# Down scale rows issued by ScalarE and ahead, and gate and up zero points added in the rotary layer

**Profile.** One profiled execution on the slowest core, in us unless ns is written; L12 is line 12 of the kernel. 1 busy time (PEld: TensorE's weight loads), 2 busy tenths in 40 slices (PEclk: granted clock), 3 DMA queues, 4 the chain that ended last, 5 costly groups with the idle time before them and its releaser, 6 DMA issues.

```text
span 416.5 us, 4748 instructions; the slowest of 8 cores (408.9 to 416.5 us)
## 1 busy us (share of the span) xinstructions
PE 334.1 (80%) x1535; PEld 216.4 (52%) x1535; DVE 216.2 (52%) x635; ACT 124.9 (30%) x339; POOL 104.9 (25%) x130
## 2 busy tenths in 40 slices
PE   0798897967939957976778899999998799538994
PEld 0597656644525534543434455555554467327772
DVE  6647470657524605625356433344541868664764
ACT  3443212240322420430200121111223268205562
POOL 2334050022312303302100312111111368302553
PEclk9999599898997986996989999999998999957999
DMA  7999979636779897896954698977775556000000
GB/s 202 255 313 339 322 195 201 159 101 145 154 256 227 187 282 139 238 285 130 226 154 153 205 229 236 326 218 234 206 232 144 156 168 216 0 0 2 2 2 25
DMA packets 25299, 75.64 MB, mean 182 GB/s; under 512 B 3326, under 2 KB 4122, under 8 KB 25268
## 3 DMA queue, kind: packets, MB, share of 16 engines
q1 hardware_dynamic: 17712, 56.39, 43.6%
q0 software_dynamic: 7040, 18.44, 21.7%
q10 hardware_dynamic: 516, 0.44, 0.5%
HBM read 78.61 MB, written 0.32 MB: 190 GB/s over the span
## 4 chain that ended last, share of the span: by engine, by line
PE 56%; DVE 16%; DMA 11%; ACT 7%; POOL 5%; issue 5%; DVEq 0%; ACTq 0%
PE bank L1271 13%; DMA sb_l_ctx_twice<-in_f_down_scale_rows 11%; PE bank L1160 10%; PE bank L1260 3%; PE bank L1232 3%; PE bank L1188 3%; PE bank L912 3%; PE bank L718 3%; DVE sb_f_gate L1793 2%; PE bank L1201 2%; ACT sb_qT L1768 2%; ACT sb_probs L1035 1%; PE bank L1246 1%; PE bank L706 1%; PE bank L54 1%
## 5 line engine op out<-in xcount | busy, mean ns | idle before, releaser
L1271 PE MATMUL bank<-sb_weights,sb_heads 128*128 128x512 f32 x128 | 65.4, 659 | 0.8 <-DVE sb_heads L1146 0.8
L1160 PE MATMUL bank<-sb_weights,sb_x_normed_turned 128*128 128x512 f32 x128 | 61.3, 609 | 0.7 <-ACT sb_x_normed_turned L318 0.7
L945 POOL TENSOR_TENSOR sb_probs<-sb_probs,sb_a_rtotal 128x256 f32<-128x256 f32 (+1 forms) x16 | 10.8, 674 | 147.7 <-DVE sb_a_rtotal L1137 147.7
L1271 PEld LDWEIGHTS bank<-sb_weights,sb_heads 128*128 128x128 f32 x128 | 26.4, 218 | 28.8 <-issue 27.6
L1146 DVE COPY sb_heads<-bank 128x512 f32<-128x512 f32 x16 | 11.1, 691 | 43.4 <-PE bank L1260 43.4
L1160 PEld LDWEIGHTS bank<-sb_weights,sb_x_normed_turned 128*128 128x128 f32 x128 | 23.0, 196 | 19.1 <-issue 18.0
L1012 ACT ACTIVATE sb_qT<-bank 128x512 f32<-128x512 f32 x16 | 9.6, 597 | 77.8 <-PE bank L1201 77.8
L1246 PE MATMUL bank<-sb_ident,sb_probs 128*128 128x128 f32 x48 | 9.5, 315 | 24.6 <-DVE sb_probs L945 19.9
L232 POOL TENSOR_TENSOR sb_weights_low<-sb_weights,sb_weights_high 128x384 fp32r<-128x384 f32 (+2 forms) x18 | 23.3, 1319 | 17.2 <-ACT sb_weights_high L224 17.1
L1819 PEld LDWEIGHTS bank<-sb_f_x_part,sb_wide_weights 128*128 128x128 bf16 x336 | 20.9, 102 | 7.7 <-issue 3.5
L1819 PE MATMUL bank<-sb_f_x_part,sb_wide_weights 128*128 128x128 bf16 x336 | 22.2, 226 | 0.9 <-ACT sb_f_x_part L1757 0.7
(11 more groups left out here) (271 smaller groups left out, 668.2 us busy)
## 6 DMA issues: line engine op xcount, KB each, us to landing
sb_weights<-in_a_w SPq DMA_DIRECT2D x72, 512.0 KB, 5.8
sb_wide_weights<-in_a_w SPq DMA_DIRECT2D x8, 512.0 KB, 12.5
sb_wide_weights<-in_f_down POOLq DMA_DIRECT2D x7, 512.0 KB, 10.8
sb_wide_weights<-f_minus_down_zeros POOLq DMA_DIRECT2D x7, 512.0 KB, 11.7
sb_wide_weights<-in_f_gate_up POOLq DMA_DIRECT2D x7, 512.0 KB, 6.6
sb_wide_weights<-f_minus_gate_up_zeros POOLq DMA_DIRECT2D x7, 512.0 KB, 9.1
sb_weights<-in_f_down SPq DMA_DIRECT2D x5, 512.0 KB, 5.6
sb_weights<-in_f_gate SPq DMA_DIRECT2D x4, 512.0 KB, 4.1
```

The lines of the kernel that those rows point to most:

```text
L1160: last = pe.matmul(q_ps[g][:, :], m.xT[:, k, :], w[:, i * D:(i + 1) * D], start=(k == 0), stop=(k == KT - 1))
L1271: last = pe.matmul(y_ps[:, :], o[:, h, :, :].rearrange("p b r -> p (b r)"), w[:, c], start=(g == 0 and h == 0), stop=(g == G - 1 and h == ...
```

**Timings so far.**

| what | before |
|---|---|
| measured time, median of 3 | 421.28 us (419.57 to 423.75) |
| profiled execution, its own time | 418.35 us |
| span of the slowest core in it | 416.5 us |
| TensorE busy | 334.1 us (80%) |
| VectorE busy | 216.2 us (52%) |
| ScalarE / GpSimd busy | 124.9 us (30%) / 104.9 us (25%) |
| SyncE's queue | 56.39 MB, 43.6% of 16 engines' span |
| GpSimd's queue | 18.44 MB, 21.7% |
| issue to landing of a gate-and-up zero-point DMA, x7, 512 KB | 9.1 us |
| share of the chain that ended last in DMA of scale rows | 11% |

**Computes.**

```python
def dequantize(imatrix, scales, zeros, group_size, out_dtype):
    rs = jnp.repeat(scales, group_size, axis=0)
    rz = jnp.repeat(zeros, group_size, axis=0)
    return ((imatrix.astype(rs.dtype) - rz.astype(rs.dtype)) * rs).astype(out_dtype)

gate = jax.nn.silu(jnp.dot(x, gate_proj))
up = jnp.dot(x, up_proj)
return jnp.dot(gate * up, down_proj)
```

**Patch.** The scale rows are issued by ScalarE's queue: three pairs before the layer's first work, each further pair after the probabilities of the groups 2, 3 and 4 have been turned (pair g + 1 after group g). The accumulating DMAs of gate and up are issued in the rotary layer, one after GpSimd's share of each of the groups 0 to 6. The loads of gate and up stay, counted by two semaphores in place of one.

```diff
--- before.py
+++ after.py
@@ -973,6 +973,7 @@
 
     def scalar(act):
         if not rotary:
+            beside.scalar(act, None)
             act.wait_ge(m.s_xT, turned(layer))
             for b in range(BATCHES):
                 act.activation(swapped[:, :, 1 - b, :], m.xT[:, :, b * C:(b + 1) * C], ACT.Copy).then_inc(s_swapped, 1)
@@ -1636,7 +1637,7 @@
     g_ps, u_ps, y_ps = m.ps[1:3], m.ps[3:5], m.ps[5]
     S = lambda h: m.sem(f"f3_{h}")
 
-    s_gu, s_down, s_first = S("gate_up_loaded"), S("down_loaded"), S("down_first_loaded")
+    s_gu, s_down, s_first = [S(f"gate_up_loaded_{i}") for i in range(2)], S("down_loaded"), S("down_first_loaded")
     s_scale = [S(f"down_scale_rows_{i}") for i in range(3)]
     s_wd = S("down_weights_scaled")
     s_small, s_zeros, s_minus, s_kept = S("scales_loaded"), S("zeros_loaded"), S("zeros_negated"), S("minus_zeros_kept")
@@ -1671,7 +1672,9 @@
 
     def add_gate_up(pool, i):
 
-        pool.wait_ge(s_gu, 16 * (i + 1))
+        if i == 0:
+            for u in range(2):
+                pool.wait_ge(s_gu[u], 16 * ((QT // 2 + 1 - u) // 2))
         pool.dma_start(gu[:, 2 * i:2 * i + 2, :].rearrange("p t n -> p (t n)"), minus_gu[:, 4 * i * D:4 * (i + 1) * D].to_broadcast([P, 4 * D]),
                        accum_op=ALU.add).then_inc(s_gz, 16)
     ph.add_gate_up = add_gate_up
@@ -1688,7 +1691,7 @@
     ph.add_rest = add_rest
 
     def load_gate_up(pool, i):
-        pool.dma_start(gu[:, 2 * i:2 * i + 2, :], m.d["f3_gate_up"][2 * i:2 * i + 2].rearrange("t p n -> p t n")).then_inc(s_gu, 16)
+        pool.dma_start(gu[:, 2 * i:2 * i + 2, :], m.d["f3_gate_up"][2 * i:2 * i + 2].rearrange("t p n -> p t n")).then_inc(s_gu[i % 2], 16)
     ph.load_gate_up = load_gate_up
 
     def load_down(pool):
@@ -1700,12 +1703,12 @@
     def scale_row(t):
         return m.d["f3_down_scale_rows"][t:t + 1, :].to_broadcast([P, D])
 
-    def load_scales(pool, i, buffers):
+    def load_scales(act, i, buffers):
 
         if i >= 3:
-            pool.wait_ge(s_wd, 2 * (i - 2))
+            act.wait_ge(s_wd, 2 * (i - 2))
         for j in range(2):
-            pool.dma_start(buffers[j][:, :], scale_row(FIRST + 2 * i + j)).then_inc(s_scale[i % 3], 16)
+            act.dma_start(buffers[j][:, :], scale_row(FIRST + 2 * i + j)).then_inc(s_scale[i % 3], 16)
     ph.load_scales = load_scales
 
     def scale_down(ve, i, j, buffers):
@@ -1898,11 +1901,13 @@
             if g < QT // 2:
                 pool.wait_ge(m.group_sems["kv"], g + 1)
                 quantised.load_gate_up(pool, g)
-            if 1 <= g <= QT // 2:
-                quantised.add_gate_up(pool, g - 1)
-            if g < QT // 2 - 1:
-                quantised.load_scales(pool, g, first.staging[g % 3])
         beside_latent.beside = latent_gpsimd
+
+        def latent_load(act, g):
+
+            for i in range(3) if g is None else [g + 1] if 2 <= g <= QT // 2 - 3 else []:
+                quantised.load_scales(act, i, first.staging[i % 3])
+        beside_latent.scalar = latent_load
 
         def latent_scale(ve, g, j):
             if 1 <= g < QT // 2:
@@ -1916,6 +1921,8 @@
                 quantised.load_first(pool, gated.staging)
             if g == 1:
                 quantised.add_first(pool)
+            if g < QT // 2:
+                quantised.add_gate_up(pool, g)
         beside.beside = rotary_gpsimd
 
         def rotary_scale(ve, g):
```

**Forecast.** The prediction took TensorE as close to full in the normed layer except at VectorE's halts for scale rows, and busy 11.94 of 12 us in the rotary one. Sum: 421.3 - 25.5 + 3 = 398.8 us; forecast 399 us, range 393 to 407 us.

**After the run.** Run time went down by 4.6%.

| what | before | after |
|---|---|---|
| measured time, median of all four executions | 421.46 us (419.57 to 423.75) | 401.99 us (399.99 to 419.12) |
| ratio, 95% interval | | 0.9536 (0.9471 to 0.9601) |
| profiled execution | 418.35 us | 399.99 us |
| span of the slowest core in it | 416.5 us | 398.0 us |

The kernel became 4.6% faster, about 19.5 us. Some executions took 4 to 40 us more, whichever kernel ran; the ratios and the times of the experiments are medians without them, and by that measure the kernel after took 401.3 us.

A forecast was written before the change was run, and what follows sets the result against it.

The forecast's parts named there:

- The gain in the normed layer: Normed layer: three halts of VectorE for scale rows vanish, giving back 8.95, 9.59 and 7.0 us, 25.5 us in all.
- Its reason, rows issued behind other transfers and too short before use: Normed layer: GpSimd issues rows behind a gate-and-up load and an accumulating DMA, one group before use; halts take 21.7 us.
- Three pairs of rows issued by ScalarE before the layer starts, taken as free: Before the normed layer: the first three pairs of rows are issued there on another queue; the sum held no cost.
- 2 us of smaller waits in the normed layer and 1 us in the rotary one: Losses: perhaps 2 us of normed-layer waits; 1 us in the rotary layer, GpSimd's issue and the first down tiles.
- The accumulating DMAs in the rotary layer, near to free: Rotary layer: seven accumulating DMAs land where weight transfers run ahead and have slack, at 1 us of loss.
- The strongest way to a slower end: Rotary layer: seven accumulating DMAs starve the weight stream by 4 us each, 28 us, ending about 424 us; slower-by-over-1% chance 0.02.

**Why the prediction was right, and which step it missed.**

The main cause of the gain is that VectorE no longer halts for the scale rows in the normed layer. Before, three such halts of 21.7 us stood on the slowest core (21.3 us per core in the median), each with TensorE behind it: from the row maxima to the end of the first halt it was busy 3.31 of 7.78 us. After, there is none, and the stretch from the first row maxima to the last went from 111.8 to 85.7 us on the slowest core (109.1 to 85.3 in the median).

**The gain in the normed layer: right.** The prediction took about 9 us for each of two halts and 7 for the third, a halt's wait and a restart of TensorE at a lower clock, 25.5 us in all. The stretch fell by 26.1 us on the slowest core, 23.8 us in the median of the cores; group by group the three halts gave back 8.5, 9.6 and 7.9 us. The restart at a lower clock was there too: TensorE's mean granted clock was 0.74 in the 13.13 us behind the first halt and 1.00 in the group before. Over the stretch its mean rose from 0.88 to 0.96, and TensorE's busy time for the same work fell by 6.9 us.

**Its reason, rows issued behind other transfers and too short before use: right, and the lead is the larger part.** By lead is meant the time from the issue of a row to the moment when VectorE is ready for it. Before, the row of the first halt was issued at 108.46 us:

```profile
108.46 0.92 POOL L1708 DMA_DIRECT2D sb_l_ctx_twice<-in_f_down_scale_rows  x1
```

VectorE stood ready for it from 115.87 us (122.75 less the halt of 6.88), and it landed after some 14.3 us: 7.4 us of lead against 14.3. After, the pair issued at 127.77 us is used at 148.51 us, 20.7 us later, and rows land in 7.9 to 14.7 us. The landing itself hardly changed, with a median of 10.0 us before and after; the lead did. Each remedy by itself leaves a part of the 21.3 us per core. With the accumulating DMAs taken out of the layer 9.0 us are left, and with ScalarE issuing the rows besides, but not ahead, 8.3 us. With the rows put in front of each group's transfers 10.9 us are left, and they landed no sooner than before. With the rows ahead but all by GpSimd, beside the accumulating DMAs, 7.4 us are left. Rows ahead and by ScalarE, with the DMAs left where they were, leave none. So beside those DMAs the rows need both the lead and the other queue. Whether rows ahead in GpSimd's queue would do once the DMAs are away was not run. The Trainium skill, on the page "DMA: Bandwidth & Descriptors", section "SWDGE vs HWDGE vs iDMA", says that the queues of GpSimd and those of SyncE and ScalarE are different ones inside the same DMA engines, which take turns between them. The traces fit this, though the turns themselves show in none: rows issued ahead between the groups took a median of 21.5 and 26.4 us to land in GpSimd's queue, behind its other transfers, and 10.9 and 14.9 us in ScalarE's own with the same DMAs under way.

**Three pairs of rows issued by ScalarE before the layer starts, taken as free: missed.** This is the term that the sum lacked. The six issues held ScalarE for 9.31 us on the slowest core (6.6 to 9.3 us on the eight), the swapped copies of x waited behind them, and with them the key and value products of TensorE; the first row maxima came at 97.3 in place of 88.7 us (94.3 in place of 88.9 in the median of the cores). With these six issued by GpSimd, while it had nothing to do, the kernel took 395.2 us in place of 401.3 us (ratio to before 0.942 in place of 0.9536), and the first row maxima came at 88.2 us, median of the cores, in place of 94.3.

**2 us of smaller waits in the normed layer and 1 us in the rotary one: not found on the slowest core.** There is no halt left, and the rotary layer took 104.33 us before and after; TensorE idled 0.3 and 0.4 us more there on two other cores. That the forecast of 399 us was only 3 us under the 402.0 us measured (median of all executions) owes something to luck: these 3 us stood in the sum where the late start belonged, 8.5 us on the slowest core and 5.4 us in the median, and the gain of the stretch was 23.8 us in the median where 25.5 had been taken.

**The accumulating DMAs in the rotary layer, near to free: right.** TensorE stayed busy 11.94 of 12 us there with the DMA share up from 0.72 to 1.02. Weights are loaded up to eight buffers ahead, and SyncE's queue still waited 45.8 us for TensorE to free them on one line. The strongest way to a slower end that the prediction named, a weight stream starved by 4 us at each such DMA, did not occur.

**Not foreseen: moving those DMAs has a worth of its own even when no halt is left.** With the rows moved alone the kernel took 404.5 us (0.9675 of before), and the normed layer's stretch was 2.3 us longer than with the whole change (87.6 in place of 85.3). TensorE waited there for weights, 0.7 to 4.0 us on each core, and on none with the whole change. The layer between the normed and the rotary one was 1.2 us longer as well, at a lower granted clock (0.74 in place of 0.85 on most cores) and without a wait for weights; it was as long with those DMAs moved alone, so that part can't be put down to them, and its cause is open.

The two parts do not add up: rows alone gave 3.3% and DMAs alone 3.0%, the whole 4.6%, as both cure the same halts.

What stays open is why the first issue by ScalarE took 4.69 us and others 0.45 to 1.95 us there, while between the groups one took 0.33 to 0.76 us. It was not so for every issuer: two issues by SyncE in the same stretch took 0.33 us each, as elsewhere, and six by GpSimd, where it made them instead, 0.57 to 0.60 us each. No run separates the cause.

**What to carry to other kernels.**

Where an engine in order waits for a small transfer, compare two numbers in the trace: the time from its issue to its use, and its time from issue to landing in that very queue, with what stands ahead of it; here 7.4 us stood against 14.3. Give it lead first, and where larger transfers fill that queue another queue, but count the issues as work of the engine that makes them and place them where that engine idles. Transfers that nobody needs soon go where the loads have buffers to run ahead; here a DMA share of 1.02 there did no harm.

**What the runs showed of the hardware.**

An issue of a 256 KB broadcast row cost ScalarE 0.33 to 0.76 us between the groups and, for the first at the layer's start, 3.30 to 5.08 us on the eight cores; GpSimd took 0.57 to 0.60 us for each of six in a row. A DMA share of 1.02 over 12 us, with weight transfers landing in a median of 10.8 in place of 5.6 us over the layer, took nothing from TensorE in the rotary layer of the slowest core, and at most 0.4 us on the others (0.7 us once the first three pairs of rows were issued by GpSimd). In the normed layer TensorE never waited for weights before; with the halts gone and the same seven DMAs left there it did, on every core, and the stretch was 2.3 us longer than without them. Behind a halt in which TensorE was busy 3.31 of 7.78 us its granted clock was 0.74 for 13.13 us, against 1.00 in a group without a halt; the layer between the normed and the rotary one takes 10.0, 11.7 or 12.9 us on one core or another by a granted clock of 1.00, 0.85 or 0.74.
